# The VectorE order of the adapter accumulation and the second activation residue in a fused FFN kernel

### What is the reference?

```python
# block 0: each batch row picks one of 8 rank-16 adapters, then a 16-head FFN
Bx  = einsum('bni,bri->bnr', x, B[adapter_ids])        # 2048 -> 16
c   = einsum('bnr,bor->bno', Bx, A[adapter_ids])       # 16 -> 2048
t   = c[..., perm] as 16 heads of 128
t   = gelu(einsum('bhd,hdm->bhm', t, up))              # 128 -> 512
t   = einsum('bhm,hmd->bhd', t, down)                  # 512 -> 128
x   = x + t (columns put back)
# block 1: a per-session two-layer mixer over the tokens, then a dense layer
h   = gelu(x masked, mixed with W_sess[session] + b)   # 128 -> 256 per batch row
y   = (h @ W2 + b2) * time mask
x   = x + y @ dequantized(qweight).T + bias
```

### What does the change do?

In a step that accumulates an adapter chunk, VectorE runs `bx_add` ahead of the second `low`, where it ran behind it. Instructions, their sizes and all other orders are the same.

```diff
@@ step() of the vector engine
                     v.tensor_tensor(xcl_[:, par, :, cols], TX.rearrange("p (b t) -> p b t", b=GB),
                                     xch_[:, par, :, cols].bitcast(F32), ALU.subtract).then_inc(s_xl, 1)
+                if group is not None:
+                    bx_add(group, k % HQ)
                 if now and group is not None:
                     dve.wait_ge(s_gl, 2 * s + 2)
                     low(k % 2, 1, s_gs)
-                if group is not None:
-                    bx_add(group, k % HQ)
                 if dn:
```

### Where does the old version spend its time?

The page is one execution under the profiler, slowest core; times in us unless marked ns, Lnnn a source line. Parts: engine busy times, 40 slices in busy tenths (PEclk is TensorE's granted clock), DMA queues, the critical chain, the costliest instruction groups (busy, mean ns, idle before and its releaser), DMA issues. The chain is left out here.

```text
span 2071.3 us, 37802 instructions
## 1 busy us (share of the span) xinstructions
PE 1874.7 (91%) x10784; PEld 1488.2 (72%) x10785; DVE 1445.8 (70%) x1935; ACT 1350.2 (65%) x1835; POOL 964.6 (47%) x941
## 2 busy tenths in 40 slices
PE   3467888999999999999999699789999899999996
PEld 1146666878887788878888587577887788778875
DVE  4446565888888888888888668887377636763677
ACT  1055566888888888888888553545565566556654
POOL 4236645665656555475555276525042413241335
PEclk9689999999999999999999899999999999999998
DMA  7966654844547555574445587558456745775575
GB/s 255 323 217 212 219 185 162 221 149 154 160 148 202 156 152 155 171 199 140 141 146 162 163 282 240 188 166 265 138 185 209 248 149 181 233 229 158 176 239 188
DMA packets 228985, 397.12 MB, mean 192 GB/s; under 512 B 26497, under 2 KB 104705, under 8 KB 226306
## 3 DMA queue, kind: packets, MB, share of 16 engines
q1 hardware_dynamic: 102000, 198.38, 31.4%
q0 software_dynamic: 48384, 152.87, 22.3%
q10 hardware_dynamic: 78482, 44.48, 7.2%
HBM read 285.52 MB, written 110.12 MB: 191 GB/s over the span
## 5 line engine op out<-in xcount | busy, mean ns | idle before, releaser
L938 PE MATMUL psum<-yh,qf 128*128 128x512 f32 x1792 | 710.4, 396 | 51.1 <-DVE yl L1406 25.3
L940 PE MATMUL psum<-yl,qf 128*128 128x512 f32 x1792 | 705.5, 394 | 0.0
L938 PEld LDWEIGHTS psum<-yh,qf 128*128 128x128 f32 x1792 | 341.5, 191 | 137.9 <-issue 32.5
L714 POOL TENSOR_TENSOR x1r<-x1r,zero_part 128x512 f32<-128x512 f32 x128 | 200.3, 1565 | 480.0 <-ACT zero_part L1145 370.2
L1105 ACT ACTIVATE qf<-qi 128x1024 fp32r<-128x1024 int8 x224 | 238.7, 1066 | 278.2 <-PE psum L940 169.0
L940 PEld LDWEIGHTS psum<-yl,qf 128*128 128x128 f32 x1792 | 341.6, 191 | 69.7
L820 PE MATMUL psum<-act_h,dwt 128*128 128x512 f32 x1024 | 346.3, 419 | 2.6 <-DVE act_l L1292 2.6
L1292 DVE TENSOR_TENSOR act_l<-act_raw,act_h 128x1024 fp32r<-128x1024 f32 x256 | 318.4, 1244 | 26.5 <-ACT act_raw L1007 26.5
L1005 ACT ACTIVATE act_h<-psum 128x1024 fp32r<-128x1024 f32 x256 | 265.2, 1036 | 17.7 <-PE psum L799 17.5
L1007 ACT ACTIVATE act_raw<-psum 128x1024 f32<-128x1024 f32 x256 | 267.0, 1043 | 0.0
L597 POOL DMA_INDIRECT x_rows<-xt,step_x_idx x128 | 143.8, 1124 | 242.9 <-DVE xt L1350 221.3
(11 more groups left out here) (105 smaller groups left out, 2907.5 us busy)
## 6 DMA issues: line engine op xcount, KB each, us to landing
y_raw_a<-y_rows SPq DMA_DIRECT2D x288, 256.0 KB, 4.4
xch<-xT SPq DMA_DIRECT2D x64, 512.0 KB, 3.7
x1r<-x_rows SPq DMA_DIRECT2D x128, 256.0 KB, 4.7
out<-out_rows POOLq DMA_DIRECT2D x128, 256.0 KB, 4.2
y_rows<-y_turned ACTq DMA_DIRECT2D x120, 256.0 KB, 2.6
y_raw_b<-y_rows SPq DMA_DIRECT2D x96, 256.0 KB, 4.5
gw<-g_parts SPq DMA_DIRECT2D x48, 256.0 KB, 5.4
g_parts<-gpart ACTq DMA_DIRECT2D x24, 256.0 KB
```

Source lines behind the costliest of these rows:

```text
L714: nc.gpsimd.tensor_tensor(x1r[:, n % 4, :], x1r[:, n % 4, :], zt[:, n % 2, :], ALU.add).then_inc(s_xz, 1)
L938: nc.tensor.matmul(psum[:, n, :], qf[:, x % QF, n * P:(n + 1) * P], yh[:, x % 4, :], start=first_mm, stop=False, skip_group_check=True)
L940: mm = nc.tensor.matmul(psum[:, n, :], qf[:, x % QF, n * P:(n + 1) * P], yl[:, x % 4, :], start=False, stop=kk == HK - 1, skip_group_check ...
```

### How fast was the old version?

| quantity | value |
|---|---|
| time, median of 3 (lowest to highest) | 2075.06 us (2074.98 to 2075.99) |
| profiled execution: its time, its span | 2073.03 us, 2071.3 us |
| mean granted TensorE clock | 0.966 |
| busy: PE, DVE, ACT, POOL | 91%, 70%, 65%, 47% of the span |
| second `low` and first `low` together (L1292) | 256 instructions, 318.4 us, mean 1244 ns |
| transposes of `turn_y` (L834) before which PE waited for `bx_sb` | 16, 21.2 us in all |

### What was expected?

It took TensorE's transposes, waiting for VectorE's bx_add to free the PSUM bank, as the bound: 18.2 us gained minus 4.6 us for GpSimd leaves 13.6 us, perhaps a little more; forecast 2061.0 us, range 2055.5 to 2067.5.

### Did it help?

Faster: a run takes 0.89% less time than it did.

The changed kernel takes 2058.80 us (median of 5 runs, 2054.87 to 2064.01), against 2075.06 us before (5 runs by now, 2074.58 to 2085.68, with the same median): 16.3 us less, a ratio of 0.9911 with a 95% interval of 0.9885 to 0.9937. The profiled execution took 2056.06 us, its span is 2054.4 us.

A forecast was written before the change was run, and what follows sets the result against it.

The forecast's parts named there:

- the gain of a step: In steps with transposes, bx_add and the transposes start 1.14 us earlier (275.39 - 274.25), so each step shortens by 1.14 us.
- the later subtraction would cost nothing: The second low ends 0.28 us later on VectorE; its reader is over 3 us away and VectorE then idles 3.81 us.
- the first 8 of the 24 accumulating steps: These steps have no turn_y, so no transposes wait for bx_add, and they give nothing.
- 16 steps of 1.14 us: All that follows in each of the 16 steps hangs on the transposes, so the gain is 18.2 us.
- 4.6 us for GpSimd: At the group copied at 319.8, longer waits for GpSimd probably swallow the gain of the four steps before: 4.6 us.
- the way to a slower kernel: Low, down product and next GELUs slip behind late GpSimd: 0.28 us in 24 steps, two 5 us waits; 2082 us, slower 0.02.

### Why was the prediction right, and where one of its terms was not?

The main cause of the measured 16.3 us: in 16 steps of stage 1 TensorE's transposes could not reuse a PSUM bank until VectorE had read the adapter chunk out of it, and that read stood in VectorE's queue behind a subtraction of 1.22 us. With the read ahead of the subtraction a step without register loads fell from 10.09 to 8.95 us. The step is shorter by all of the 1.14 us because TensorE, ScalarE and VectorE wait for one another in a loop through these transposes. Two runs show that it is this wait. With the old order kept, but the chunk in another bank, the wait is gone and the kernel takes 2039.08 us instead of 2074.60 (ratio 0.9817); that is more than the wait itself, as register loads behind it in TensorE's queue became free too. With the old order kept and the subtraction run twice, these steps grow by 1.26 us and the kernel takes 2100.48 us.

- The prediction took the gain of a step as the distance between the starts of the subtraction and of the read, 1.14 us. Right for the usual step: 10.09 - 8.95 = 1.14 us. VectorE was no rival for the end although it did the same work, since it idles in each step for the result of the mixer; that idle time shrank from 3.81 to 2.66 us.
- It held that the later subtraction would cost nothing, its reader being a step away. Right: in the changed kernel the transposes follow each other as fast as the shorter chain allows.
- It held that the first 8 of the 24 accumulating steps, which have no transposes in the bank, give nothing. Right: with the new order in these alone the kernel took 2075.33 us, ratio 0.9998 (0.9983 to 1.0013).
- It reckoned 16 steps of 1.14 us, 18.2 us in all. Between the first and the sixteenth of the transposes lie 15 steps, for which that makes 17.1 us; two executions of the changed kernel were 13.5 and 18.0 us shorter there than the traced execution of the kernel before. In the first execution the 3.6 us that are missing come down to two steps, which fell 3.4 us short; the other 13 gave 14.6 us, near 13 times 1.14. In these two a cast on VectorE took 3.43 us beside GpSimd's copies of the selected adapter (1.16 us beside them in the kernel before), the next transposes waited 2.95 us for it, and the granted clock fell behind that wait. They took 15.25 and 10.53 us, where the kernel before had 14.54 and 10.09 and the second execution 13.70 and 9.15. With the copies left out the longest cast took 0.89 us. The sum had no term for such chances.
- Once in four steps TensorE loads registers behind the transposes and stands still for 1.5 us or more. The sum counted these steps like the others, and for the difference that was no fault, since both kernels have the stands: 7.9 us in four of them before, 6.4 and 6.2 us in the two executions after.
- It took off 4.6 us for GpSimd, which it believed to be late at the group whose first copy ran at 319.8 us, so that the gain of the four steps ahead of it would be lost. This step failed. Both waits for GpSimd, 5.5 and 5.0 us, stood ahead of the first of the 16 steps: TensorE's next work behind its wait started at 180.65 us, and the copy that waited ran at 185.05 us. They are there in the changed kernel as well (4.5 and 5.6 us), with no gain ahead of them to swallow. TensorE's wait even became 1.0 us shorter: GpSimd's copies of the selected adapter took 3.65 us instead of 4.65, because the second subtraction, now behind the waiting read, no longer ran beside them. (This cause is read from six traces that agree on it; no run was made for it.) It was a guess at where two waits belonged that the rows gave only as totals; their places in the trace would have told.
- As the way to a slower kernel it named the subtraction slipping behind a read that waits for a late GpSimd. That happens once, at the first of the 16 steps, where the subtraction started at 183.72 us instead of 178.37, but the transposes there were not later for it: they waited for the same read in either order. The price of 2082 us does not come out of its terms: 24 times 0.28 us and two waits of 5 us on top of 2075.06 make 2091.8 us.
- The range, 2055.5 to 2067.5 us, held the 2058.80 us, and the point of 2061.0 us was 2.2 us off. That is partly luck: a deduction of 4.6 us that did not occur stood in for losses that the sum left out. The other part of the 16.3 us, outside the 15 steps, is not settled: in the first execution 1.5 us came ahead of them and some 1.9 us behind. In the second execution the first transposes started at 185.75 us, no earlier than before, and what lies behind the sixteenth took 10.1 us more than before, though the median of its five runs is again 16.3 us below that of before.
- A further gain lay in what the change did not touch. A wait of 0.2 us is left ahead of the transposes, and it is enough to keep TensorE's queue from running ahead, so that four loads at 0.3 us each still show as a stand of 1.6 us, at times with a fall of the clock behind it. With the loads put ahead of the transposes, and nothing else different from the changed kernel, the four steps with loads fell from 49.5 to 35.8 us in all and the kernel from 2061.93 to 2048.19 us. The 15 steps together gave 10.4 us of this, since GpSimd's copies then lengthened the steps behind; that both differences are 13.7 us is chance.

### What carries over to other kernels?

A read that frees a PSUM bank for TensorE belongs ahead of all longer work of its engine that has a later reader; the gain of a step is the distance between the two starts, as long as the engine idles in each step. Compare a long step with the same step of the kernel before: what both have is no loss of the change. Look then at what stands in TensorE's own queue right behind the wait: register loads cost nothing while the queue runs ahead, and their full time when it must wait even 0.2 us. Moving such loads ahead of the wait, or the data into a bank that is needed later in the step, gave some 14 and 19 us more than the reordering here; the second also took the wait itself away. Waits that a profile gives as a total have to be placed in time before a loss is reckoned from them.

### What did the runs show of the hardware?

- A register load on TensorE took 0.30 us (296 to 318 ns in these steps of the changed kernel), and four of them, with what is done around each, 1.5 to 1.7 us of stillness (1.55 to 2.37 us in the kernel before, where one load took 1.08 us). With no wait ahead of them they did not show at all: with the chunk in another bank they started 1.8 us ahead of the transposes that stand before them in the queue, while TensorE was still at earlier products, and the step took 8.56 us like most others. In the changed kernel they started at 202.1 us, behind the transposes at 201.90.
- While GpSimd copied the selected adapter (128 x 256 float32, four times in 2.4 to 3.0 us in the first execution of the changed kernel), a cast of 128 x 1024 on VectorE took 3.43 us instead of 0.69, and a mask of 128 x 512 took 2.05 instead of 0.75. Without these copies the longest cast took 0.89 us in the accumulating steps and no mask was over 0.85. The copies suffer too: ahead of the 16 steps they took 4.65 us with two subtractions of 128 x 1024 beside them, the second of which took 1.64 us instead of 1.22, and 3.65 us with the first alone. The Trainium skill, "GPSIMD Engine Reference", Key points, has it that GpSimd "shares its SBUF interfaces with VectorE", with contention where VectorE's instruction is in a two-port mode or has two inputs in SBUF; the trace agrees that the two engines hold each other up, with 3.43 against 0.69 us. Which of the two cases the cast falls under no run here shows.
- The granted clock fell to its lower level, 1.2 GHz, behind stands of TensorE of 1.67 and 2.95 us, and a fall behind the register loads lengthened a step by 1.6 us (12.4 against 10.8 us in the kernel without the copies). It did not come each time: of that kernel's four stands of about 1.6 us two were followed by one. Where TensorE stood still least, with the chunk in another bank (busy 129.2 of 131 us) or with the loads ahead, the clock was 1.00 through the stretch, and 0.89 where it waited most. The Trainium skill, "TensorE: Matmul & The Clock Gate", What's actually happening, calls the throttled state the default that activity releases; by the stretches at 0.52 and 0.57 the trace agrees.
- One kernel's times spread: the changed kernel's five runs lie between 2054.87 us at a mean clock of 0.967 and 2064.01 us at 0.962.
